# Fused LoRA linear and paged attention: the prologue in another order, with the key rope tables on DVE

## The chip, the core and the metric

One core of a Trainium2 chip runs the whole program in one launch. The metric is the device time of one execution in microseconds, the median of the executions shown. TensorE is PE in the profile (PEld is its weight load), VectorE is DVE, ScalarE is ACT, GpSimd is POOL, and SyncE is SP, which only starts transfers.

## The reference, cut to what matters

Eight sequences of 128 tokens and 512 features go through two residual layers. The first is a linear layer with a LoRA term picked for each sequence; the second is attention with 32 query and 8 key heads of 128 over 512 cached positions, fetched page by page, and the 128 new ones.

```python
x = x + (x @ W.T + b + (x @ A[i]) @ Bm[i] * 2)          # i: the adapter of the sequence
q, k, v = x @ Wq.T, x @ Wk.T, x @ Wv.T
q, k = rope(rmsnorm(q) * q_norm_w, pos), rope(rmsnorm(k) * k_norm_w, pos)   # pos = cache_seqlen + token
k_all, v_all = concat(k_cache[block_table], k), concat(v_cache[block_table], v)
scores = where(valid, q @ k_all.T / sqrt(128), -1e30)    # valid: cached position < cache_seqlen
x = x + (softmax(scores) @ v_all).reshape(...) @ Wo.T
```

All of it is float32. A product is made of three matmuls of a high and a low half (hi·hi, hi·lo, lo·hi); the halves are made by ACT (high) and by DVE or POOL (low = whole − high).

## The kernel before, in words

Every engine has its own instruction list, written out by hand, and executes it in order; the lists meet in semaphores. There are two parts.

**The prologue** makes the first layer for the eight batches and what attention needs. TensorE's list (L572 to L594): warm-up matmuls, `linear(0)` to `linear(3)` (x·W for the first four batches), then for b = 0 to 6: `lora_h(b+1)` (the small product x·A), from the fifth batch on `linear(b+1)`, `transpose_x1(b-1)`, `lora_out(b)`. At b = 5 it adds `project_q(0, 0)`, `project_kv(0, 0)` and `linear(6)`. Then come `transpose_q(0)`, `transpose_k(0)`, `transpose_x1(6)`. `transpose_x1(b)` waits for `add_linear(b)` of DVE (L932), which adds the linear result to x; `linear(b)` waits for the low half of x by DVE (`split_xT`, L852); `transpose_q` waits for q's rope (`rope_q2`, `rope_q3`, L950 to L962) and for the low half of the new v (`split_vnew`, L964).

**The loop** has 64 steps (8 key heads × 8 batches). Step s makes scores, softmax, p·v and the output product of its pair, and beside them projects the next pair.

DVE's list in the prologue: a memset, the indices of the adapters, `split_xT(0)`, the low halves of W, `split_xT(1)`, the page numbers (`quad_pages`, L857), positions and angles (L886 to L901: eight products of 64, the splits of x for batches 2 and 3, then one round of eight instructions of 512 for the sine and one for the cosine), then for b = 0 to 6: `split_xT(b+2)` (batches 4 to 7), `split_x1(b-1)`, `add_linear(b)`. At b = 5 it adds the transpose of the first cached keys (`transpose_cache`), their low half (`cache_lo`), `masks(0..3)` (L903: four permuting copies of the key positions, four masks, a memset), `rope_q2`, `rope_q3`, `split_vnew`. Behind the loop over b come `split_q(0)`, `split_k(0)`, `split_x1(6)` and `masks(4..7)`.

ACT (L758 to L783) makes the high halves, copies the small products (`copy_h`), makes sine and cosine after the angles, and at b = 5 `cache_hi`, a wait for all rope tables, then copies q, k and v out of PSUM and squares them.

POOL (L1199 to L1235) starts the gathers of A (eight), of B (four, then one at a time) and of the cached pages (`gather(0)` to `gather(2)`), makes the low halves of the weights, the rope tables of q and of k (`rope_tables`, L1189, four products of 512 each), the halves of the cached v (`split_v`), the cosine part of q's rope (`rope_q1`), k's rope and norm (`rope_k`, `rms_k`), the norm of q (`rms_q`) and seven index tables for the page gathers of the later heads.

SP (L362 to L392) starts all other transfers in one order: W, x transposed, the weights of q, k and v, then after all gathers of A the rows of x of the first half (L379), after the angles the key positions (L381) and x of batch 6, after the fourth linear result the rows of x of the second half (L386), the first page blocks, and after the low halves of Wq the last transposed x (L390), then the pages of later steps.

Tiles share memory: the angles and sine and cosine lie in `prob` (`flat`), the rope rows in `qk`, so that q can't be copied before all tables are made; the key positions land in a part of `flat` that the angles had used.

Of the kernel before, what the change touches and what calls it, by code (L numbers as in the profile page):

```python
# [20 lines left out]
ALU = mybir.AluOpType  # L21
# [6 lines left out]
P = 128  # L28
B = 8
# [36 lines left out]
def cond_resid_kernel(nc, x, xT, WT, bias, lora_A, lora_B, wqkv, wo, kv, ident, rope_rows, keys, ints, out):  # L66
    with ExitStack() as ctx:
# [121 lines left out]
        key_t = flat[:, B * HALF:B * HALF + L]  # L189
# [3 lines left out]
        squares_0 = [rot2[:, h * D:(h + 1) * D] for h in range(1 + REP)]  # L193
# [22 lines left out]
        a_in = sem("a_in")  # L216
# [20 lines left out]
        pos_permuted = sem("pos_permuted")  # L237
        ones_ready = sem("ones_ready")
# [96 lines left out]
        def _(sp):  # L335
# [57 lines left out]
            sp.wait_ge(lin_done, B)  # L393
            load_wo(0)
# [22 lines left out]
        def _(pe):  # L417
            def lora_h(b):
                pe.wait_ge(xT_in[b], 16)
                if b == 0:  # L420
                    pe.wait_ge(a_in, 16 * B)
# [222 lines left out]
        def _(act):  # L644
# [120 lines left out]
            for b in range(B - 1):  # L765
# [74 lines left out]
        def _(dve):  # L840
# [32 lines left out]
            v.memset(h_all[:], 1.0).then_inc(ones_ready, 1)  # L873
            dve.wait_ge(ints_in, 16)
# [8 lines left out]
            split_xT(1)  # L883
# [4 lines left out]
            for b in range(B):  # L888
                then(v.tensor_scalar(theta[:, b], invf_t, pos[:, b:b + 1], None, ALU.mult))
            for b in range(2, EARLY):  # L890
                split_xT(b)
            for dst, quarter in ((sin_t, 0.0), (cos_t, 0.25)):
                then(v.tensor_scalar(turns, theta, 1 / TWO_PI, quarter, ALU.mult, ALU.add))
                then(v.tensor_scalar(turns, turns, ROUND, None, ALU.add))
                then(v.tensor_scalar(turns, turns, -ROUND, None, ALU.add))
                then(v.scalar_tensor_tensor(out=dst, in0=turns, scalar=-float(C1), in1=theta, op0=ALU.mult, op1=ALU.add))
                then(v.scalar_tensor_tensor(out=dst, in0=turns, scalar=-float(C2), in1=dst, op0=ALU.mult, op1=ALU.add))
# [413 lines left out]
```

## Time and profile before

| | |
|---|---|
| median of 3 runs (lowest, highest) | 1141.64 us (1140.94, 1141.75) |
| the profiled execution | 1141.71 us |
| its span, first to last instruction | 1139.9 us |
| busy: PE, PEld, DVE, ACT, POOL | 99%, 87%, 78%, 71%, 72% of the span |
| mean granted clock of TensorE | 0.995 |
| chain that ended last | PE 94%, DVE 2%, POOL 1%, DMA 1%, ACT 1%, issue 1% |

The shares are means over the prologue and the loop, which have different limits. The chain of work that ended last tells which engine's work the end hangs on; a timeline of one engine lists its instructions in order, with the idle time before each and what ended it; a view of windows gives the busy time and the granted clock of a stretch.

### The profile page before, as it was taken

What the parts mean: (1) busy time and instruction counts of PE and PEld (TensorE: products, weight loads), DVE (VectorE), ACT (ScalarE), POOL (GpSimd) and SP (SyncE); (2) the same over time, 40 slices, a digit from 0 to 9 for tenths busy, and PEclk for the clock granted to TensorE, in tenths of its full rate; (3) what the DMA queues carried; (4) which work ended last, traced back from release to release, by engine and by line L of the source; (5) the groups of instructions that cost most, each with busy time, mean ns of one, the idle gap of its engine ahead of it and who ended that gap; (6) DMA issues with size and microseconds to landing.
All of it is one profiled execution on the core that took longest, in us unless ns stands there. A gap on an engine that the chain in (4) does not pass through costs nothing.

```text
span 1139.9 us, 20010 instructions
## 1 busy us (share of the span) xinstructions
PE 1126.7 (99%) x6663; PEld 992.8 (87%) x6663; DVE 887.2 (78%) x2127; ACT 807.4 (71%) x2098; POOL 815.5 (72%) x1087
## 2 busy tenths in 40 slices
PE   8989999999999999999999999999999999999998
PEld 6578888888888888888888888888888888888887
DVE  6688778777887778777788787787877878777776
ACT  4367777777777777777777777787777777777665
POOL 6767767867777777776787677777677767776752
PEclk9989999999999999999999999999999999999999
DMA  7533314522334321532233232353225323323310
GB/s 241 138 111 93 66 47 112 126 50 66 75 99 105 75 65 47 149 93 48 65 111 99 69 74 67 83 129 75 52 61 148 84 47 75 87 64 73 75 56 29
DMA packets 193103, 97.78 MB, mean 86 GB/s; under 512 B 138468, under 2 KB 175844, under 8 KB 191976
## 3 DMA queue, kind: packets, MB, share of 16 engines
q1 hardware_dynamic: 183128, 62.15, 22.6%
q0 software_dynamic: 9728, 34.08, 10.3%
q8 instruction: 53, 0.87, 0.3%
q14 instruction: 50, 0.41, 0.1%
q10 hardware_dynamic: 144, 0.26, 0.1%
HBM read 77.60 MB, written 18.87 MB: 85 GB/s over the span
## 4 chain that ended last, share of the span: by engine, by line
PE 94%; DVE 2%; POOL 1%; DMA 1%; ACT 1%; issue 1%; SPq 0%; DVEq 0%; POOLq 0%
PE ps_r L329 13%; PE ps_r L330 13%; PE ps_r L331 13%; PE ps_s L561 12%; PE ps_s L329 7%; PE ps_s L330 7%; PE ps_s L331 7%; PE ps_o L329 6%; PE ps_o L331 6%; PE ps_o L330 6%; PE ps_r L482 2%; PE ps_r L487 1%; DMA ring_in<-xT 1%; DMA ring_in<-WT 0%; PE ps_r L445 0%
## 5 line engine op out<-in xcount | busy, mean ns | idle before, releaser
L722 ACT ACTIVATE prob<-prob,neg_max,rs 128x640 f32<-128x640 f32 x256 | 236.4, 924 | 135.1 <-DVE neg_max L997 135.1
L991 DVE CUSTOM_DVE_ANT_0 prob<-ps_s,mask 128x640 f32<-128x640 f32 x256 | 209.2, 817 | 114.4 <-PE ps_s L331 106.9
L1138 POOL TENSOR_SCALAR prob<-prob,inv_sum 128x640 f32<-128x640 f32 x191 | 217.2, 1144 | 51.9 <-DVE inv_sum L1002 49.4
L850 DVE TENSOR_TENSOR pT_lo<-ps_s,pT_hi 128x512 fp32r<-128x512 f32 x252 | 161.7, 684 | 23.6 <-ACT pT_hi L735 23.6
L735 ACT ACTIVATE pT_hi<-ps_s 128x512 fp32r<-128x512 f32 x252 | 137.0, 598 | 43.2 <-PE ps_s L561 43.2
L561 PEld LDWEIGHTS ps_s<-eye,prob 128*128 128x128 f32 x1260 | 145.2, 140 | 17.7 <-issue 0.8
L329 PE MATMUL ps_s<-kT_hi,qT_hi 128*128 128x320 f32 x512 | 158.8, 310 | 0.3 <-DVE qT_lo L850 0.3
L561 PE MATMUL ps_s<-eye,prob 128*128 128x128 f32 x1260 | 158.3, 273 | 0.1
L330 PE MATMUL ps_s<-kT_lo,qT_hi 128*128 128x320 f32 x512 | 158.3, 309 | 0.0
L331 PE MATMUL ps_s<-kT_hi,qT_lo 128*128 128x320 f32 x512 | 158.1, 309 | 0.0
L1142 POOL TENSOR_SCALAR ssb<-ss 128x4 f32<-128x4 f32 x64 | 23.1, 361 | 150.1 <-ACT b_all L695 150.1
L329 PE MATMUL ps_o<-pT_hi,v_hi 128*128 128x512 f32 x252 | 110.1, 437 | 0.0
L329 PEld LDWEIGHTS ps_s<-kT_hi,qT_hi 128*128 128x128 f32 x512 | 96.6, 189 | 6.5 <-issue 0.7
L330 PEld LDWEIGHTS ps_s<-kT_lo,qT_hi 128*128 128x128 f32 x512 | 96.7, 189 | 5.7
L331 PE MATMUL ps_r<-ring,x1T_lo 128*128 128x512 f32 x256 | 101.4, 396 | 0.0
L329 PE MATMUL ps_r<-ring,x1T_hi 128*128 128x512 f32 x256 | 101.0, 395 | 0.0
L330 PE MATMUL ps_r<-ring,x1T_hi 128*128 128x512 f32 x256 | 100.9, 394 | 0.0
L329 PE MATMUL ps_r<-wo_hi,oT_hi 128*128 128x512 f32 x252 | 99.8, 396 | 0.0
L1120 POOL DMA_INDIRECT kv_raw<-kv,idx x64 | 71.5, 1117 | 39.5 <-POOL v_lo L1133 36.6
L330 PE MATMUL ps_r<-wo_lo,oT_hi 128*128 128x512 f32 x252 | 99.7, 395 | 0.0
L331 PE MATMUL ps_r<-wo_hi,oT_lo 128*128 128x512 f32 x252 | 99.5, 395 | 0.0
L331 PE MATMUL ps_o<-pT_hi,v_lo 128*128 128x512 f32 x252 | 99.3, 394 | 0.0
(211 smaller groups left out, 3041.1 us busy)
## 6 DMA issues: line engine op xcount, KB each, us to landing
k_bounce<-kv_raw SPq DMA_DIRECT2D x64, 256.0 KB, 2.6
k_blocks<-k_bounce SPq DMA_DIRECT2D x256, 64.0 KB, 4.2
ring_in<-wqkv SPq DMA_DIRECT2D x8, 1024.0 KB, 7.5
ring_in<-wo SPq DMA_DIRECT2D x8, 1024.0 KB, 6.5
wkv_raw<-wqkv SPq DMA_DIRECT2D x8, 512.0 KB, 5.6
out<-acc SPq DMA_DIRECT2D x7, 256.0 KB, 2.7
ring_in<-WT SPq DMA_DIRECT2D x4, 256.0 KB, 4.7
acc<-x SPq DMA_DIRECT2D x1, 1024.0 KB, 5.5
```

Of the source, the lines that this page charges most:

```text
L329: pe.matmul(o, w_hi, m_hi, start=first, stop=False)
L330: pe.matmul(o, w_hi, m_lo, start=False, stop=False)
L331: return pe.matmul(o, w_lo, m_hi, start=False, stop=last)
L482: mm = pe.transpose(ps_r[:, PROJ_KV, h * P:(h + 1) * P], rot[:, h * D:(h + 1) * D], eye[:])
L561: mm = pe.transpose(ps_s[:, t % 4, h * P:(h + 1) * P], prob[:, h, t * P:(t + 1) * P], eye[:])
L722: nc.scalar.activation(prob[:, h], prob[:, h], ACT.Exp, scale=rs[:, b % 2, h:h + 1], bias=neg_max[:, h:h + 1], accum_out=row_sum[:, h:h + ...
L735: nc.scalar.activation(pT_tiles[t][0], ps_s[:, t % 4], ACT.Copy).then_inc(p_hi, 1)
L850: return v.tensor_tensor(dst, whole, hi.bitcast(F32), ALU.subtract)
L991: v.tensor_tensor_reduce(out=prob[:, h].rearrange("p (a n) -> p a n", a=2), in0=ps_s[:, 2 * (h % 2):2 * (h % 2) + 2, 0:NH], in1=mask[:, b] ...
L1120: q.indirect_dma_start(out=kv_raw[:, s % 2].rearrange("p t n -> p (t n)"), out_offset=None, in_=kv_quads, in_offset=bass.IndirectOffsetOnA ...
L1138: q.tensor_scalar(prob[:, h], prob[:, h], inv_sum[:, h:h + 1], 1.0, ALU.mult, ALU.mult).then_inc(prob_pool, 1)
L1142: q.tensor_scalar(ssb[:, 0:REP], ss[:, b % 2, 0:REP], D * EPS, 1.0, ALU.add, ALU.mult).then_inc(ss_q_biased, 1)
```

## The change

Nothing in the loop is computed in another way. In the prologue:

- DVE splits x of batches 1 to 3 in a row, ahead of the page numbers. The angles are one product of 512, and one round brings them into the range for both sine and cosine.
- The key positions are loaded on SP ahead of the weights, into `rot`; the four permuting copies stand ahead of the first addition. The masks stand in pairs behind additions 1, 2, 4 and 5, and one memset for all batches stands at the start.
- The rope tables of k are made by DVE (`key_tables`), behind the fifth addition. At b = 5 the cosine product of q (`rope_q1`) is DVE's too, and the rope and `split_vnew` stand ahead of `transpose_cache` and `cache_lo`. The scratch of the squares is moved to `flat`, and two waits for the squares are dropped.
- ACT copies and squares q, k and v ahead of `cache_hi`.
- POOL starts the gathers of A in three groups, with those of B between; k's rope and norms follow `split_v`, ahead of the last gather of B and `gather(2)`; the index tables stand at the end of the first step of the loop.
- A's gathers have a semaphore each; SP's load of the first rows of x waits for the fourth. SP's first load of Wo also waits for the masks.

```diff
-        key_t = flat[:, B * HALF:B * HALF + L]
+        key_t = rot[:, 0:L]
-        squares_0 = [rot2[:, h * D:(h + 1) * D] for h in range(1 + REP)]
+        squares_0 = [flat[:, 2 * HID + h * D:2 * HID + (h + 1) * D] for h in range(1 + REP)]
...
@@ SP
+            sp.dma_start(key_t, keys).then_inc(keys_in, 16)
             load_wq(0)
             load_wkv(0)
-            sp.wait_ge(a_in, 16 * B)
+            sp.wait_ge(a_in[EARLY - 1], 16)
             sp.dma_start(acc[:, 0:EARLY], x[0:EARLY].rearrange("b t n -> t b n")).then_inc(x_in[0], 16)
             sp.wait_ge(angles_ready, 1)
-            sp.dma_start(key_t, keys).then_inc(keys_in, 16)
...
             sp.wait_ge(lin_done, B)
+            sp.wait_ge(masks_ready, 1 + B)
             load_wo(0)
@@ ACT
                 if b == B - 3:
-                    cache_hi(0, 0)
                     act.wait_ge(table_step, TABLE_STEPS)
                     copy_q(0)
                     copy_kv(0, 0)
                     square_k(0, 0, squares_0)
                     square_q(0, 0, range(REP), squares_0)
+                    cache_hi(0, 0)
@@ DVE
             v.memset(h_all[:], 1.0).then_inc(ones_ready, 1)
+            v.memset(mask[:, :, L:NKEY], 0.0).then_inc(masks_ready, 1)
...
-            split_xT(1)
+            for b in range(1, EARLY):
+                split_xT(b)
             quad_pages()
...
-            for b in range(B):
-                then(v.tensor_scalar(theta[:, b], invf_t, pos[:, b:b + 1], None, ALU.mult))
-            for b in range(2, EARLY):
-                split_xT(b)
-            for dst, quarter in ((sin_t, 0.0), (cos_t, 0.25)):
...
+            then(v.tensor_tensor(theta, invf_t[:, None, :].to_broadcast([P, B, HALF]), pos[:, :, None].to_broadcast([P, B, HALF]), ALU.mult))
+            then(v.tensor_scalar(turns, theta, 1 / TWO_PI, None, ALU.mult))
+            then(v.tensor_scalar(turns, turns, ROUND, None, ALU.add))
+            then(v.tensor_scalar(turns, turns, -ROUND, None, ALU.add))
+            for part_of_turn in (C1, C2, C3):
+                then(v.scalar_tensor_tensor(out=theta, in0=turns, scalar=-float(part_of_turn), in1=theta, op0=ALU.mult, op1=ALU.add))
+            then(v.tensor_scalar(turns, theta, float(np.pi / 2), -TWO_PI, ALU.is_gt, ALU.mult))
+            then(v.scalar_tensor_tensor(out=cos_t, in0=turns, scalar=float(np.pi / 2), in1=theta, op0=ALU.add, op1=ALU.add))
+            then(v.tensor_scalar(sin_t, theta, PI_IN, -PI_IN, ALU.min, ALU.max))
+            then(v.tensor_scalar(cos_t, cos_t, PI_IN, -PI_IN, ALU.min, ALU.max))
             v.memset(minus_half[:], -0.5).then_inc(angles_ready, 1)
...
+            def rope_q1(b):
+                dve.wait_ge(q_copied, 1)
+                dve.wait_ge(table_step, TABLE_STEPS)
+                v.tensor_tensor(heads(rot), heads(qk), cos_q[:, b:b + 1].to_broadcast([P, REP, D]), ALU.mult).then_inc(q_cos, 1)
...
+            def key_tables():
+                per_b = lambda n: n[:, None, :].to_broadcast([P, B, HALF])
+                dve.wait_ge(table_step, 3)
+                dve.wait_ge(sincos_ready, 2)
+                v.tensor_tensor(cos_k[:, :, 0:HALF], cos_t, per_b(kw_t[:, 0:HALF]), ALU.mult).then_inc(table_step, 1)
...
+            permute_keys()
             for b in range(B - 1):
...
                 add_linear(b)
+                if b < 2:
+                    masks((2 * b, 2 * b + 1))
                 if b == 2:
                     split_wq_0()
                     split_wkv(0)
+                if b == 4:
+                    key_tables()
+                if b in (3, 4):
+                    masks((2 * b - 2, 2 * b - 1))
                 if b == B - 3:
-                    transpose_cache(0, 0)
-                    cache_lo(0, 0)
-                    masks(range(0, B // 2))
+                    rope_q1(0)
                     rope_q2(0, 0)
                     rope_q3(0)
                     split_vnew(0, 0)
+                    transpose_cache(0, 0)
+                    cache_lo(0, 0)
...
-            masks(range(B // 2, B))
@@ POOL
+            gather_A(range(0, 4))
+            gather_B(0)
+            gather_B(1)
+            gather_A(range(4, 6))
+            gather_B(2)
+            gather_B(3)
+            gather_A(range(6, 8))
...
             gather(1)
             gather_B(6)
-            rope_tables((cos_k, sin_k), kw_t, minus_w_t[:, 1], EARLY + 3)
             split_v(0, 0)
             pool.wait_ge(vc_ready, 2)
+            pool.wait_ge(table_step, TABLE_STEPS)
+            rope_k(0, 0)
+            pool.wait_ge(angles_ready, 1)
+            rms_k(0, 0)
+            gather_B(7)
+            rms_q(0, 0)
             pool.wait_ge(k_out[0], 16)
             gather(2)
-            gather_B(7)
-            rope_q1(0, 0)
...
+                    if s == 0:
+                        for n in range(1, HK):
+                            q.tensor_scalar(idx[:, n], idx_f[:], float(n * PAGES * QUADS), 1.0, ALU.add, ALU.mult).then_inc(idx_step, 1)
```

## Rows read from the trace of the kernel before

**Rows 1.** Windows of the prologue and of the loop: busy by engine, granted clock.
```profile
core 0: us, PE busy (x) PEld busy (x) DVE busy (x) ACT busy (x) POOL busy (x), PEclk, DMA share, GB/s
...
0.00:80.00 80.00, 70.50 (x345) 52.74 (x346) 56.41 (x122) 36.03 (x80) 55.42 (x70) 0.94 0.52 160
200.00:400.00 200.00, 200.00 (x1197) 178.12 (x1196) 157.80 (x382) 147.99 (x388) 146.04 (x196) 1.00 0.35 85
```

**Rows 2.** TensorE's timeline: start, us, instruction, [idle before it and releaser].
```profile
15.21 0.50 PE L329 MATMUL ps_r<-wo_hi,pT_hi 128*128 128x512 f32 x1 [2.11 <-DVE pT_lo L850]
...
22.54 1.05 PE L423 MATMUL ps_o<-acc,prob 128*16 128x128 f32 x8
...
26.42 0.66 PE L452 MATMUL ps_s<-eye,acc 128*128 128x128 f32 x4
...
29.52 0.66 PE L452 MATMUL ps_s<-eye,acc 128*128 128x128 f32 x4 [0.41 <-DVE acc L936]
...
59.91 1.11 PE L482 MATMUL ps_r<-eye,rot 128*128 128x128 f32 x4 [5.28 <-DVE v_lo L850]
...
62.53 0.61 PE L329 MATMUL ps_s<-kT_hi,qT_hi 128*128 128x320 f32 x1 [0.31 <-DVE qT_lo L850]
```

**Rows 3.** Windows of two stretches at a low granted clock.
```profile
16.50:19.80 3.30, 3.30 (x9) 2.56 (x8) 3.13 (x6) 2.69 (x6) 2.69 (x3) 0.51 0.12 37
...
59.90:64.25 4.35, 4.03 (x15) 3.39 (x16) 3.36 (x7) 2.65 (x4) 2.96 (x8) 0.50 0.00 0
```

**Rows 4.** DVE's timeline, page numbers to the end of an angle round.
```profile
9.76 0.18 DVE L859 TENSOR_TENSOR table_diff<-small_f 128x24 f32<-128x24 f32 x1
...
11.94 2.49 DVE L889 TENSOR_SCALAR prob<-qk,pos 128x64 f32<-128x64 f32 x8
14.46 1.29 DVE L850 TENSOR_TENSOR pT_lo<-acc,pT_hi 128x512 fp32r<-128x512 f32 x2
15.67 0.55 DVE L893 TENSOR_SCALAR prob<-prob 128x512 f32<-128x512 f32 x1
...
19.41 0.43 DVE L899 TENSOR_SCALAR prob<-prob 128x512 f32<-128x512 f32 x1
```

**Rows 5.** ACT's timeline: high halves of x, weight splits, the last x.
```profile
9.80 1.34 ACT L678 ACTIVATE pT_hi<-acc 128x512 fp32r<-128x512 f32 x2 [0.68 <-DMA acc<-xT]
...
18.06 1.13 ACT L662 ACTIVATE wkv_hi<-wkv_raw 128x512 fp32r<-128x512 f32 x2
...
47.02 0.63 ACT L678 ACTIVATE pT_hi<-ring_in 128x512 fp32r<-128x512 f32 x1 [3.60 <-DMA ring_in<-xT]
```

**Rows 6.** DVE's timeline from the split of the last x.
```profile
47.69 1.80 DVE L850 TENSOR_TENSOR pT_lo<-ring_in,pT_hi 128x512 fp32r<-128x512 f32 x1 [4.64 <-ACT pT_hi L678]
...
53.01 2.42 DVE L907 COPY ring_in<-prob 128x128 f32<-128x128 f32 x4
55.46 2.21 DVE L911 TENSOR_SCALAR mask<-ring_in,small_f 128x512 bf16<-128x512 f32 x4
...
58.10 0.43 DVE L956 TENSOR_TENSOR rot<-qk,sin_q 128x256 f32<-128x256 f32 x1
...
61.69 0.69 DVE L850 TENSOR_TENSOR qT_lo<-ps_r,qT_hi 128x512 fp32r<-128x512 f32 x1 [0.64 <-ACT qT_hi L714]
```

**Rows 7.** POOL's timeline around the second stop and in the first step.
```profile
47.65 1.29 POOL L1133 TENSOR_TENSOR v_lo<-kv_raw,v_hi 128x512 fp32r<-128x512 f32 x1
...
52.93 1.29 POOL L1176 TENSOR_TENSOR rot<-qk,cos_q 128x512 f32<-128x512 f32 x1 [1.37 <-ACT qk L690]
...
59.41 1.96 POOL L1235 TENSOR_SCALAR idx<-idx_f 128x8 int32<-128x8 f32 x7
...
81.04 0.20 POOL L1142 TENSOR_SCALAR ssb<-ss 128x4 f32<-128x4 f32 x1 [2.25 <-ACT b_all L695]
```

**Rows 8.** SP's timeline: the second half of x's rows, the last x.
```profile
36.71 1.76 SPq L386 DMA_DIRECT2D acc<-x  x4
...
40.66 2.02 SPq L390 DMA_DIRECT2D ring_in<-xT  x1
```

More of the change, by code:

```diff
@@ L215, in cond_resid_kernel @@
         bias_in = sem("bias_in")
-        a_in = sem("a_in")
+        a_in = [sem(f"a_in{b}") for b in range(B)]
         b_in = [sem(f"b_in{slot}") for slot in range(NB)]
@@ L887, in _ @@
             dve.wait_ge(consts_in, 32)
-            for b in range(B):
-                then(v.tensor_scalar(theta[:, b], invf_t, pos[:, b:b + 1], None, ALU.mult))
-            for b in range(2, EARLY):
-                split_xT(b)
-            for dst, quarter in ((sin_t, 0.0), (cos_t, 0.25)):
[L893 to L897, printed above, removed]
-                then(v.scalar_tensor_tensor(out=dst, in0=turns, scalar=-float(C3), in1=dst, op0=ALU.mult, op1=ALU.add))
-                then(v.tensor_scalar(dst, dst, quarter * TWO_PI, None, ALU.add))
-                then(v.tensor_scalar(dst, dst, PI_IN, -PI_IN, ALU.min, ALU.max))
@@ new lines, in _, with permute_keys @@
+            then(v.tensor_scalar(sin_t, theta, PI_IN, -PI_IN, ALU.min, ALU.max))
+            then(v.tensor_scalar(cos_t, cos_t, PI_IN, -PI_IN, ALU.min, ALU.max))
+            v.memset(minus_half[:], -0.5).then_inc(angles_ready, 1)
+            def permute_keys():
+                dve.wait_ge(keys_in, 16)
+                for t in range(CT):
+                    v.tensor_copy(key_pos[:, t * P:(t + 1) * P].rearrange("p (i t r) -> p i t r", i=PGRP, t=CT),
+                                  key_t.rearrange("p (t i r q) -> p i t r q", t=CT, i=PGRP, q=CT)[:, :, :, :, t]).then_inc(pos_permuted, 1)
@@ L910, in masks @@
+            def masks(batches):
+                dve.wait_ge(pos_permuted, CT)
                 for b in batches:
-                    then(v.tensor_scalar(mask[:, b, 0:L], key_pos, seq_f[:, b:b + 1], MASKED, ALU.is_ge, ALU.mult))
-                then(v.memset(mask[:, batches[0]:batches[-1] + 1, L:NKEY], 0.0))
+                    v.tensor_scalar(mask[:, b, 0:L], key_pos, seq_f[:, b:b + 1], MASKED, ALU.is_ge, ALU.mult).then_inc(masks_ready, 1)
             def split_wq_0():
@@ L989, in maximum @@
                     dve.wait_ge(rs_q_ready, s + 1)
+                if s == 0 and h == 0:
+                    dve.wait_ge(masks_ready, 1 + B)
                 dve.wait_ge(scores_done, s * REP + h + 1)
@@ L1121, in gather, with gather_A @@
                                      in_offset=bass.IndirectOffsetOnAxis(ap=idx[:, s // B, s % B:s % B + 1], axis=0)).then_inc(kv_in[s % 2], 16)
+            def gather_A(batches):
+                for b in batches:
+                    q.indirect_dma_start(out=a_b[:, b].rearrange("p t r -> p (t r)"), out_offset=None, in_=lora_A,
+                                         in_offset=bass.IndirectOffsetOnAxis(ap=a_idx[:, b:b + 1], axis=0)).then_inc(a_in[b], 16)
             def gather_B(b):
@@ L1199, in _ @@
             pool.wait_ge(idx_ready, 1)
-            for b in range(B):
-                q.indirect_dma_start(out=a_b[:, b].rearrange("p t r -> p (t r)"), out_offset=None, in_=lora_A,
-                                     in_offset=bass.IndirectOffsetOnAxis(ap=a_idx[:, b:b + 1], axis=0)).then_inc(a_in, 16)
-            for b in range(NB):
-                gather_B(b)
+            gather_A(range(0, 4))
[5 more added lines that the diff above has]
+            gather_A(range(6, 8))
             pool.wait_ge(kv_idx_ready, 1)
```

25 lines of the change are left out of this document (6 added, 19 removed).

## The prediction, made before the result was known

> **What bounds the kernel now.** I read the windows first. From 200 to 400 us TensorE is busy all the time at the full clock; in the first 80 us it is busy for 70.5 and its mean clock is 0.94 [rows 1]. The change touches only what runs before the attention loop and one POOL job in its first step, so at most what those 80 us lose can be had. The second view is TensorE's timeline. It stops twice: 2.11 us before the third linear, released by DVE's low half of x, and 5.28 us before the first transposes of q, released by DVE's low half of v; between them is one wait of 0.41 us [rows 2]. Third, the granted clock: after each of the two stops there is a stretch at 0.51 and 0.50, the lower of the two levels, 1.2 GHz, of 3.3 and 4.35 us [rows 3]. One such stretch costs half its length, 1.6 and 2.2 us. All of it is 2.1 + 1.6 + 0.4 + 5.3 + 2.2 = 11.6 us, the ceiling of any gain here.
>
> Why DVE is late shows in its own timeline. For the first stop: between its second and third low half of x it makes the page numbers and the angles, from 9.76 to 14.46 [rows 4]; ACT had the high halves 2 and 3 by 11.14 [rows 5]. For the second: after the fifth batch DVE does four permuting copies and four masks from 53.01, and starts on q's rope only at 58.10, 5.09 us later [rows 6]. Yet right before that stretch it had stood idle 4.64 us, waiting for the last x [rows 6].
>
> **First stop.** With the splits of x in one row, the fourth ends at about 11.14 + 0.69 = 11.85 (two take 1.29 [rows 4]), and the third linear needs only the third split, at about 11.2, where it could start at 15.21 − 2.11 = 13.1. So the stop goes whole, and the slow stretch behind it with it: linears 3 and 4 end 2.1 + 1.6 = 3.7 earlier, and the first small product, at 22.54 now [rows 2], starts at 18.8.
>
> **What is late next: the first addition.** The first transposes of x1 come 3.88 us after that product (26.42 − 22.54 [rows 2]): due at 22.7. They need the first addition, which DVE now does behind the angles and the four permuting copies. From 11.85: page numbers and positions 2.18 (9.76 to 11.94), one product of 512 instead of eight of 64 (0.69 against 2.49), turns and three subtractions 3.74 (15.67 to 19.41), then a wrap, one sum and two clamps for about 2.1: 20.6 [rows 4]. The copies at their 2.35 [rows 6] bring 22.95, the addition 0.65: 23.6. TensorE waits 0.9 us, 2.8 us ahead of before. At the second transposes it had waited 0.41 [rows 2]; DVE's two masks, 0.55 each [rows 6], lie in the time in which it waited for ACT, so most of the 0.41 comes back. I carry **3.2 us** from here to the fourth batch. Bounds: 2.8 (nothing comes back) and 3.7 (the addition is not late).
>
> **Loads and queues that are passed.** The keys now go out on SP before the weights of q: 256 KB ahead of 1024. ACT ends its weight splits at 19.2 [rows 5]; a quarter more bytes could make that some 1 to 2 us later, and its next work, the first small copy, is due at 18.8 + 1 = 19.8. A loss of up to 1 us is in the range, half of it hidden behind the late addition. The wait for the fourth A gather instead of the eighth lets x of the first half go out earlier, so the first addition isn't held by it. On POOL the gathers of B pass those of A for batches 4 to 7, which are read many us later. SP's new wait for the masks stands before the first Wo load, which waits for the eighth linear anyway. POOL's third page gather and its last B gather move behind k's rope and norms; both are read in the attention loop. The seven index tables (1.96 us) move to the end of the first step, where POOL stands idle 2.25 [rows 7]: nothing, and without that cover it would be POOL's next rms_q that is late, by as much as sticks out, up to 1.96.
>
> **Second stop.** What starts the tail is the last x, which SP asks for behind the x rows of the second half; those wait for the fourth linear's result (SP at 36.71), and the load lands with ACT's start at 47.02 [rows 5, 8]. All of it moves by 3.2: 43.8. Before that, in DVE's hole of 4.64, stand the four key tables (4 × 0.69 = 2.8) and two masks (1.1), together 3.9: hidden. Masks 2 to 5 lie in waits for ACT. From the landing to the first scores it took 62.53 − 47.02 = 15.5 us. Out of it go the 5.09 of copies and masks, and 0.64 of waiting for the high half of q [rows 6], since the transposes of q no longer run at the end of DVE's list; in comes the cosine product from POOL, 0.69. The tail is then 10.5, the scores start at 54.3, 8.2 us earlier. TensorE's own work would allow q's transposes at 59.91 − 5.28 − 3.2 = 51.4; the rope is done near 49 (0.64 of ACT, seven DVE pieces of 0.3 to 0.86), so the 5.28 us go, and 1 to 2 us of shorter waits stay, for the seventh addition and the low half of q. POOL's rope of k and its norms take less than the 5.2 us from the end of its cosine product at 54.2 to 59.41 [rows 7], so k is ready by about 51. From 62.53 to 64.25 the clock was at 0.50 [rows 3]: another 0.9 us, if it doesn't fall again.
>
> In the tail I leave the split of 1.80 us as it is, where its equals take 0.69: it began at 47.69, while POOL's low half of v ran from 47.65 to 48.94 [rows 6, 7], and it ended 0.55 us after that. POOL will be elsewhere then, but DVE's rope will run beside POOL's rope of k, so I keep 1.1 us for one such meeting. The Trainium skill (SBUF — State Buffer, Who interferes with whom) says that a DVE instruction with two SBUF inputs and a GpSimd instruction that reads SBUF take turns at a shared port, the second blocked until the first ends; the row agrees (1.80 against 0.69), and the rule speaks against moving the key tables, whose products have two such inputs, to DVE. By it the tables would meet POOL's low half of v once, 1.3 us more in the hole: 5.2 against 4.64, and the sum would lose 0.6.
>
> **The sum.** 8.2 + 0.9 = 9.1 us, of the profiled execution: its span of 1139.9 becomes 1130.8, and with the 1.8 us that lie around the span (1141.71 − 1139.9) **1132.6 us**. The profiled run stands within 0.1 us of the median of the three, so the same number holds against it. The loop behind is TensorE-bound [rows 1] and passes the gain on.
>
> **Rivals.**
> 1. *The clock falls again.* The stops left are 0.9 us and 1 to 2 us; stops of 2.11 and 5.28 brought the low level, the 0.41 one did not [rows 2, 3]. Nothing between them is shown. One slow stretch costs 1.6: 1134.2. Chance 0.15.
> 2. *The rope is not "as soon as projected".* DVE's rope stands behind the split of the last x, ACT's copy of q too. If that load lands at 47.0 as now (its packets queue behind the page blocks and a page gather), 3.2 us are lost: 1135.8. For it: it took 6.3 us from issue, 2.0 of it in issuing [rows 8]. Against: all that stands before it moves with it. Chance 0.10.
> 3. *DVE and POOL meet more often*, as the split of 1.80 us did: rope against rope, key tables against the halves of v. Two more meetings at 1.1 on the tail: 1134.8. Against it: the tables have the hole of 4.64 around them [rows 6]. Chance 0.08.
> 4. *Slower: the holes are not where the work is put.* DVE becomes the bound from the first addition to the seventh: all that was added there lies on TensorE's path, copies 2.35, eight masks 4.4, tables 2.8, rope 0.7: 10.2 us. Each addition then stops TensorE for over a us, and three slow stretches of 1.6 are added. 10.2 + 4.8 − 11.6 = 3.4: 1145.1. It decides from the point at which the stops between additions are as long as the 2.11 that brought the low clock. Against it: DVE's holes in this stretch, 4.64 before one split alone. Chance 0.04.
>
> **Chances.** The forecast has 0.60, with its own range of 1130.4 (no meeting, no late addition) to 1133.8 (late weights). The remaining 0.03 is a loss that I don't see, ending near no change. The range reaches down to 1130.4 and up to 1135.8, taking in rivals 1 to 3. A measurement of this kernel tells about 0.2% from no change, 2.3 us: faster 0.93, same 0.03, slower 0.04.
>
> **What would show it.** After: no stop before the third linear and no slow stretch near 17 us; the first small product near 18.8; a wait of about 0.9 before the first transposes of x1, released by DVE's addition; the last x landing near 43.8; key tables and masks before it on DVE; no stop before q's transposes; scores near 54. The prediction is wrong if the clock shows a slow stretch in the first 60 us, if the stop before q's transposes stays, released by q's copy or the split of the last x, or if TensorE waits anywhere behind the first scores.

## The result and the profile after

Over twelve executions the median is 1135.53 us (1131.98 to 1141.27), against 1141.55 us (1139.69 to 1142.5) for the kernel before: a ratio of 0.9953, 95% interval 0.9935 to 0.997. That is faster, as forecast, but by 5.4 us instead of 9.1 (the medians lie 6.0 apart); the ratio, on the 1141.64 us of the first table, gives 1136.3 us, outside the range of 1130.4 to 1135.8.

The twelve do not scatter evenly. Six have a mean granted clock of 0.998 to 1.0 and took 1131.98 to 1133.81 us; six have 0.993 to 0.995 and took 1137.24 to 1141.27 us; nothing lies between. The means of the two groups are 6.1 us apart, and the median is the middle between them, a time that no execution took: the first group took what was forecast (1132.6), the second did not. The profiled execution is the shortest of the second kind: 1137.24 us, span 1135.4 us, so the rows of this kernel show that kind.

TensorE's timeline of the kernel after (start, us, instruction, in brackets the idle time before it and what ended it; code lines of the new kernel are shifted by a few):

```profile
18.86 1.05 PE L424 MATMUL ps_o<-acc,prob 128*16 128x128 f32 x8
...
24.19 0.66 PE L453 MATMUL ps_s<-eye,acc 128*128 128x128 f32 x4 [1.38 <-DVE acc L938]
...
57.94 0.66 PE L453 MATMUL ps_s<-eye,acc 128*128 128x128 f32 x4 [0.62 <-DVE acc L938]
58.72 0.39 PE L330 MATMUL ps_s<-kT_hi,qT_hi 128*128 128x320 f32 x1
```

The stop before the third linear [rows 2] is gone: the small product that started at 22.54 starts at 18.86. The stop of 5.28 us before the transposes of q is gone as well. In their place stand a new wait of 1.38 us before the first transposes of x1 and one of 0.62 us for the seventh addition. Two such short waits can't eat the missing time. The windows show what does (columns: stretch, then us and the busy time of each engine, granted clock, DMA share, GB/s):

```profile
core 0: us, PE busy (x) PEld busy (x) DVE busy (x) ACT busy (x) POOL busy (x), PEclk, DMA share, GB/s
21.80:25.20 3.40, 2.02 (x14) 1.36 (x14) 1.76 (x3) 2.31 (x5) 2.77 (x6) 1.00 0.84 221
25.20:28.60 3.40, 3.40 (x13) 1.53 (x12) 3.40 (x5) 0.65 (x3) 3.24 (x4) 0.52 0.44 155
28.60:32.00 3.40, 3.40 (x10) 1.31 (x9) 2.54 (x6) 1.12 (x2) 1.68 (x2) 0.50 0.12 27
32.00:35.50 3.50, 3.50 (x11) 2.48 (x10) 3.35 (x4) 0.79 (x2) 1.67 (x2) 0.50 0.00 0
35.50:39.00 3.50, 3.50 (x17) 2.19 (x17) 0.86 (x3) 0.60 (x1) 3.50 (x3) 0.99 0.00 0
59.00:64.00 5.00, 4.84 (x26) 4.04 (x25) 4.32 (x10) 4.05 (x7) 4.04 (x5) 1.00 0.35 107
```

Behind the new wait TensorE is busy without a break, and at the lower level, 1.2 GHz, for 10.3 us. At half speed that costs 5.1 us. Before, the low stretch behind the first stop was 3.3 us long [rows 3]. The second one, behind the start of the scores [rows 3], is gone: 59 to 64 us has clock 1.00.

Who releases the wait stands in the chain of work that ended last (start, us, what):

```profile
11.04 6.29 DMA prob<-lora_A,a_idx
...
17.35 6.07 DMA acc<-x
...
23.44 0.70 DVE acc L938
```

The fourth gather of A took 6.29 us to land, SP then asked for the x rows of the first half, and these took another 6.07. DVE had finished its copies 2.2 us before and stood idle, as its timeline shows:

```profile
20.43 0.37 DVE L908 COPY ring_in<-rot 128x128 f32<-128x128 f32 x1
...
20.61 0.63 DVE L908 COPY ring_in<-rot 128x128 f32<-128x128 f32 x3
23.44 0.69 DVE L938 TENSOR_TENSOR acc<-ps_s,acc 128x512 f32<-128x512 f32 x1 [2.21 <-DMA acc<-x]
...
44.96 0.68 DVE L1055 TENSOR_TENSOR cos_k<-prob,qk 128x512 f32<-128x512 f32 x1
...
46.77 0.69 DVE L1058 TENSOR_TENSOR sin_k<-prob,qk 128x512 f32<-128x512 f32 x1
47.37 0.88 DVE L914 TENSOR_SCALAR mask<-ring_in,small_f 128x512 bf16<-128x512 f32 x2
49.46 0.69 DVE L851 TENSOR_TENSOR pT_lo<-ring_in,pT_hi 128x512 fp32r<-128x512 f32 x1 [1.22 <-ACT pT_hi L679]
...
51.27 0.68 DVE L955 TENSOR_TENSOR rot<-qk,cos_q 128x512 f32<-128x512 f32 x1
```

The same list shows the parts that went as planned: the key tables at 0.68 to 0.69 each (44.96 to 47.37), two masks at 0.88 behind them, all before the last x, and q's rope from 51.27. The last x itself lands late; SP and ACT:

```profile
17.35 0.39 SPq L381 DMA_DIRECT2D acc<-x  x1
...
42.70 3.81 SPq L391 DMA_DIRECT2D ring_in<-xT  x1
```

```profile
48.80 0.63 ACT L679 ACTIVATE pT_hi<-ring_in 128x512 fp32r<-128x512 f32 x1 [3.38 <-DMA ring_in<-xT]
```

It lands at 48.80, where 43.8 was forecast: 5.0 us, about the price of the low clock. The delay is there before the load starts: SP asks for it at 42.70, in *e1* below, where the clock stays up in this stretch, at 37.58. From its landing to the first scores (58.72) it takes 9.9 us, where 10.5 was forecast. The account closes: 5.0 − 0.6 = 4.4 late at the scores, and the span came out 4.6 above the forecast (1135.4 against 1130.8).

### The profile page after: what moved, and what is told of

Read it like the earlier page. It is cut to its first block, busy times and chain, and to the rows that moved or that the text cites. A ratio compares the mean times of both kernels' runs of the same rounds, so it can differ in the third digit from the quotient of the medians.

```text
span 1135.4 us, 20003 instructions
## 1 busy us (share of the span) xinstructions
PE 1127.2 (99%) x6663; PEld 991.7 (87%) x6663; DVE 884.4 (78%) x2118; ACT 807.4 (71%) x2098; POOL 807.8 (71%) x1082
## 3 DMA queue, kind: packets, MB, share of 16 engines
q0 software_dynamic: 9728, 34.08, 10.5%
## 4 chain that ended last, share of the span: by engine, by line
PE 94%; DMA 2%; POOL 2%; DVE 1%; issue 1%; ACT 0%; SPq 0%; DVEq 0%; POOLq 0%
PE ps_r L330 13%; PE ps_r L331 13%; PE ps_r L332 13%; PE ps_s L562 12%; PE ps_s L330 7%; PE ps_s L331 7%; PE ps_s L332 7%; PE ps_o L330 6%; PE ps_o L332 6%; PE ps_o L331 6%; PE ps_r L483 2%; PE ps_r L488 1%; DMA prob<-lora_A,a_idx 1%; DMA ring_in<-xT 1%; DMA acc<-x 1%
## 5 line engine op out<-in xcount | busy, mean ns | idle before, releaser
L331 PE MATMUL ps_o<-pT_lo,v_hi 128*128 128x512 f32 x252 | 98.9, 392 | 0.0
```

The costliest lines, as they stand in the source:

```text
L331: pe.matmul(o, w_hi, m_lo, start=False, stop=False)
```

## The experiments

**Is it the wait for x, and through the clock?** The theory: the wait of 1.38 us lies among small products, the clock falls behind it, and the kernel loses 5 us or more in the executions where it does. The rivals: the wait costs only itself; or the low clock there has another cause. Four variations of the kernel after.

*e1_x_no_wait* takes away the order between the gathers of A and the x rows:

```diff
-            sp.wait_ge(a_in[EARLY - 1], 16)
             sp.dma_start(acc[:, 0:EARLY], ...)
```

> Theory (the clock): in the changed kernel the first rows of x are asked for only when the fourth gather of A has landed (17.35 us) and land at 23.4, so TensorE waits 1.38 us before the first transposes of x1, in a stretch of small products, and in most executions its granted clock then falls to the lower level for about 10 us; that costs 4 us and more. Here SP asks for these rows right behind the weights of k and v, without the wait. The rows should land near 21.5, the wait before the first transposes be under 0.4 us, the clock be 1.00 in all executions and the time 1131 to 1133 us. Rival A (the load of the last x and DVE's tail are what is late, the low clock is not what costs): the time stays near 1136 with the same spread from 1132 to 1141. Rival B (the rows compete with the weights of q, k and v): the weight splits of ACT start a us or more later than 16.6 and the time is above 1134 at the full clock.

Measured: 1133.28 us (1132.2 to 1134.02), ratio 0.9927 [0.9914, 0.9941]; clock 0.998 to 1.0 in all five. The x rows went out at 9.49, TensorE did not wait before the first transposes, the last x landed at 43.86 and the scores started at 53.65:

```profile
22.55 0.66 PE L452 MATMUL ps_s<-eye,acc 128*128 128x128 f32 x4
```

The time is 0.3 us above what was expected, and the clock not 1.00 in all five: in the profiled execution it is 0.55 from 53.5 to 57 us, behind waits of 0.54 and 0.20 us at the end of the prologue.

*e2_x0_apart* loads x of batch 0 by itself, ahead of all that:

```diff
-            sp.wait_ge(a_in[EARLY - 1], 16)
-            sp.dma_start(acc[:, 0:EARLY], x[0:EARLY]...).then_inc(x_in[0], 16)
+            sp.dma_start(acc[:, 0], x[0]).then_inc(x0_in, 16)
+            sp.dma_start(acc[:, 1:EARLY], x[1:EARLY]...).then_inc(x_in[0], 16)
```

> As the run without the wait, but the rows of the first batch are a transfer of 256 KB of their own, ahead of the other three batches. The clock theory: these rows land near 19.5, no wait before the first transposes at all, clock 1.00 in all executions, 1130.5 to 1132.5 us. If it equals the run without the wait, the remaining wait there cost nothing. Rival A: 1136 with the spread kept. Rival B: above 1134 at the full clock.

Measured: 1132.21 us (1132.0 to 1133.88), ratio 0.9924 [0.991, 0.9938]; clock 1.0 in four of five. The windows that were at 0.52 and 0.50 in the kernel after:

```profile
25.20:28.60 3.40, 2.76 (x15) 1.40 (x14) 3.40 (x4) 1.69 (x5) 3.24 (x4) 1.00 0.39 126
28.60:32.00 3.40, 3.10 (x14) 2.51 (x15) 3.40 (x7) 0.60 (x2) 1.38 (x3) 1.00 0.08 21
32.00:35.50 3.50, 3.50 (x19) 2.11 (x18) 2.88 (x5) 1.50 (x3) 3.50 (x3) 1.00 0.26 66
```

The full clock in all of them. The waits left in this stretch, 0.41 and 0.53 us, did not bring the low level.

*e3_filler* keeps the late x, but gives TensorE six matmuls to do while it waits, whose results are not read:

```diff
+                if b == 1:
+                    for n in range(6):
+                        pe.matmul(x1T_bank[0], lw_hi[:, 0, 0:P], lw_hi[:, 0], start=True, stop=True)
                 if b:
                     transpose_x1(b - 1)
```

> The changed kernel with six more matmuls of 512 columns (1.4 us) whose result nobody reads, put where TensorE waits for the first addition, ahead of the first transposes of x1. Loads and waits stay as they are. The clock theory: the engine is not idle there, the clock stays at 1.00 in all executions, and the time is that of the fast-clock executions of the changed kernel, 1132 to 1134 us, though 1.4 us of work were added. Rival A (loads and DVE's tail, not the clock): 1136 or more, spread kept. Rival C (the low clock comes of the small products behind the wait, not of the wait): the low stretch near 25 us is there in most executions and the time is 1136 to 1139.

Measured: 1134.29 us (1132.81 to 1134.76), ratio 0.9934 [0.9921, 0.9948]; clock 0.998 to 1.0. TensorE's timeline, DVE's, and a window:

```profile
22.66 1.66 PE L586 MATMUL ps_s<-wo_hi 128*128 128x512 f32 x6
24.16 0.60 PE L453 MATMUL ps_s<-eye,acc 128*128 128x128 f32 x4
```

```profile
22.47 0.69 DVE L941 TENSOR_TENSOR acc<-ps_s,acc 128x512 f32<-128x512 f32 x1 [0.72 <-DMA acc<-x]
```

```profile
25.20:28.60 3.40, 3.40 (x18) 1.59 (x17) 3.18 (x5) 1.57 (x4) 3.24 (x4) 1.00 0.39 125
28.60:32.00 3.40, 3.40 (x19) 2.67 (x18) 3.40 (x6) 0.79 (x2) 1.57 (x2) 1.00 0.08 19
```

This run separates the idle time from the lateness. The first transposes start at 24.16, as late as in the kernel after (24.19), but TensorE is not idle before them, and the clock stays at 1.00 through the windows that had 0.52 and 0.50. On the same chip the median is 1.0 us above that of *e1*, which has neither the late start nor the fillers, and no execution reaches the 1137.24 us and more of the second group. So most of what that group loses is lost to the clock, not to the late start. By the ratios *e3* gets back 0.0019 (0.9953 to 0.9934) of the 0.0026 that *e1* gets (0.9953 to 0.9927); the intervals overlap, so this share is rough. In *e3*'s profiled execution another part of the rest is a wait of 1.62 us for the seventh addition, with a clock of 0.71 and 0.77 from 53.5 to 60 us.

One thing this trace does not show: that the clock would have fallen without the fillers. With the same loads x landed at 22.47 here, 0.97 earlier than in the kernel after (23.44); the addition was done at 23.16, and TensorE, through with its small products at 22.66, would have waited about 0.5 us, an estimate from these rows. For the fillers' part in it only the five times speak: none has a mean clock under 0.998, where six of twelve had 0.993 to 0.995. At even odds five in a row have a chance of 1 in 32.

*e4_x_later* makes the wait longer (`a_in[EARLY + 1]` in place of `a_in[EARLY - 1]`).

> The first rows of x wait for the sixth gather of A in place of the fourth (issued 5 us later, 11.04 to 16.05): they should land 3 to 5 us later and TensorE's wait grow from 1.4 to 4 to 6 us. The clock theory: the low stretch near 25 us in every execution, the good ones near 1132 gone, time 1139 to 1143. Rival A (not this wait): under 2 us more than the changed kernel.

Measured: 1138.4 us (1136.89 to 1140.49, eight executions), ratio 0.9974 [0.9963, 0.9984]; clock 0.994 to 0.997 in all of them. TensorE waits 2.27 us and then has the lower level until 39 us:

```profile
25.10 0.92 PE L453 MATMUL ps_s<-eye,acc 128*128 128x128 f32 x4 [2.27 <-DVE acc L938]
```

```profile
25.20:28.60 3.40, 3.40 (x10) 1.38 (x11) 3.23 (x4) 0.60 (x1) 3.24 (x4) 0.52 0.37 131
35.50:39.00 3.50, 3.50 (x9) 2.71 (x9) 1.77 (x1) 0.03 (x1) 3.50 (x3) 0.50 0.00 0
```

The x rows went out only 1.3 us later than in the kernel after (18.65 against 17.35), where 3 to 5 were expected, so the wait grew by 0.9 us alone and the time stayed just under the expected 1139 to 1143. The ratios differ by 0.0021, 2.4 us, mostly because no execution escaped the low clock: the longer executions of the kernel after (1137.24 to 1141.27) took as long as these. The mean clock was low in eight of eight here, in six of twelve there. This run and the three before it were on one chip, so the full clock of those three is not the chip's doing.

**What are the parts worth?** In each of the next kernels one part is undone, starting from e2, whose x comes early. Their first runs were on another chip than e2's. e2 itself was run once more on a third chip, together with two of them:

> The kernel with the x of batch 0 loaded by itself ahead of the A gathers, once more, on the chip on which the next two run, so that each part of the change can be weighed on one chip. If the part-by-part runs of the other chip may be read against the first run of this kernel, it comes again at 1132 to 1133.5 us, clock 0.998 to 1.0. If that chip was a lucky one, at 1134 to 1136.

Measured: 1132.67 us (1132.2 to 1134.83), ratio 0.9922 [0.9908, 0.9936]. So 0.9922 to 0.9924 is what the parts are held against.

*p1_splits_late* puts the eight angle products and the splits of x 2 and 3 back where they were.

```diff
-            for b in range(1, EARLY):
-                split_xT(b)
+            split_xT(1)
             quad_pages()
...
-            then(v.tensor_tensor(theta, ...))
+            for b in range(B):
+                then(v.tensor_scalar(theta[:, b], invf_t, pos[:, b:b + 1], None, ALU.mult))
+            for b in range(2, EARLY):
+                split_xT(b)
```

> From the kernel with the first batch's rows apart (1132.2 us), one part undone: the angles' eight products of 64 are back, and the splits of x for batches 2 and 3 stand behind them. By the prediction's first step the stop of 2.1 us before the third linear and the slow stretch behind it (1.6 us) come back: 3.7 us, less up to 0.6 because the first addition is then no longer what TensorE waits for: 1135.3 to 1136.2. Rival: the first stop was only hidden time, since DVE is late anyway at the first addition: under 1.5 us.

Measured: 1135.66 us (1133.56 to 1138.71), ratio 0.9949 [0.9934, 0.9965]. The first stop is back, nearly as it was [rows 2], and one of 1.34 us follows:

```profile
15.17 0.49 PE L331 MATMUL ps_r<-wo_hi,pT_hi 128*128 128x512 f32 x1 [2.06 <-DVE pT_lo L852]
...
30.41 0.66 PE L454 MATMUL ps_s<-eye,acc 128*128 128x128 f32 x4 [1.34 <-DVE acc L943]
```

By the ratios this part is worth 0.9949 − 0.9923 = 0.0026, 3.0 us; 3.7 were forecast. The intervals of the two ratios overlap a little, so the size is rough. The wait of 1.34 us, too, is followed by the lower level: 0.50 from 33 to 36 us, and full again after 36.

*p2_masks_late* puts the permuting copies and all masks behind the sixth addition and the last split, as before the change.

```diff
-            permute_keys()
...
-                if b < 2:
-                    masks((2 * b, 2 * b + 1))
...
+                    permute_keys()
+                    masks(range(0, B // 2))
...
             split_x1(B - 2)
+            masks(range(B // 2, B))
```

> From the same kernel: the four permuting copies and the first four masks stand ahead of q's rope again, the other four behind the sixth batch's split. Copies and masks took 3.2 us in all (1.1 and four of 0.49) without a meeting and 5.1 with one, all on DVE's list between the last x and the seventh addition; off go the 0.5 of waiting before the fifth linear. Expected 3 to 5 us more plus 1 to 2 for a clock that falls in the longer stop: 1136 to 1138.5. Rival (the rope has 2 us of slack under TensorE's own work, so the masks were hidden anyway): under 2 us more.

Measured: 1136.73 us (1134.57 to 1137.18), ratio 0.9957 [0.9945, 0.9969]. DVE and TensorE:

```profile
45.28 1.23 DVE L909 COPY ring_in<-rot 128x128 f32<-128x128 f32 x4
46.55 1.88 DVE L915 TENSOR_SCALAR mask<-ring_in,small_f 128x512 bf16<-128x512 f32 x4
```

```profile
52.77 0.37 PE L489 MATMUL ps_r<-eye,rot 128*128 128x128 f32 x1 [1.27 <-ACT h_all L688]
54.72 1.11 PE L454 MATMUL ps_s<-eye,acc 128*128 128x128 f32 x4 [1.58 <-DVE acc L941]
```

Copies and masks take 3.1 us on DVE ahead of the rope, and further down k's transpose and the seventh addition hold TensorE for 1.27 and 1.58 us (the addition starts at 53.98, in *e2* at 51.90); the first scores behind them take 0.61 us in place of 0.39 (the clock was 0.50 from 53.5 to 57).

*p3_tables_pool* makes the key tables on POOL again, in four products behind the tables of q.

> From the same kernel: the four rope tables of k are made by POOL again, ahead of the halves of the cached v. POOL was idle for 7.6 us before k's rope in the changed kernel, and the tables take 5.1 there; DVE loses 4.3 us of work (two of its four tables met POOL) in a stretch in which it had no idle time left. Theory (the move to DVE is worth nothing once the masks are in the holes): 1131 to 1132.5, the same or a little less. Rival (the move is what lets the copy of q, which waits for all tables, start early): POOL ends the tables later than the copy of q could start, the tail begins later, 1133.5 or more.

Measured: 1136.68 us (1136.04 to 1137.16), ratio 0.9959 [0.9946, 0.9972]. The theory missed: it had this part as nearly free. But the trace had a wait of 1.08 us before `linear(4)` as well, upstream of the edit, so the two kernels were run once more side by side:

> The key tables made on POOL, as before the change, once more and beside the kernel without that edit. Theory: the tables on POOL cost on DVE too, since masks that run beside POOL's two-input work are stretched (two masks took 4.66 us), and the last x comes later: 3 to 5 us above the kernel beside it, with waits ahead of linear 4 or before the seventh addition and a low clock behind them. Rival: the wait of 1.08 us before linear 4, which is upstream of the tables, was a chance of the first run; then the two are within 1.5 us of each other.

Measured: 1136.33 us (1135.79 to 1137.02) beside 1132.67. The two don't overlap: 3.7 us, for four products that POOL had time for. DVE, ACT and POOL:

```profile
39.70 6.66 DVE L915 TENSOR_SCALAR mask<-ring_in,small_f 128x512 bf16<-128x512 f32 x2
46.28 1.77 DVE L852 TENSOR_TENSOR pT_lo<-ring_in,pT_hi 128x512 fp32r<-128x512 f32 x1
```

```profile
43.89 0.64 ACT L680 ACTIVATE pT_hi<-ring_in 128x512 fp32r<-128x512 f32 x1 [3.73 <-DMA ring_in<-xT]
```

```profile
40.26 1.28 POOL L1218 TENSOR_TENSOR cos_k<-prob,qk 128x512 f32<-128x512 f32 x1
...
43.97 1.31 POOL L1222 TENSOR_TENSOR sin_k<-prob,qk 128x512 f32<-128x512 f32 x1
```

```profile
53.66 0.33 PE L489 MATMUL ps_r<-eye,rot 128*128 128x128 f32 x1 [1.27 <-ACT h_all L688]
55.61 1.12 PE L454 MATMUL ps_s<-eye,acc 128*128 128x128 f32 x4 [1.62 <-DVE acc L941]
```

Two masks that take 0.87 us alone take 6.66 beside the four products of POOL, which take no longer than usual (1.28 to 1.31). The first of the two takes 5.91 of it. The high half of the last x is ready at 44.53 (43.89 + 0.64), but DVE gets to the split only at 46.28, 1.8 us later than in *e2* (44.49), and takes 1.77 for it where it took 0.68 there, beside POOL's low half of v (46.15 to 47.50). TensorE waits 1.27 and 1.62 us further down. This time the wait before `linear(4)` was 0.55, as in *e2*'s first run, and the loss was the same, so that wait is not what costs. In this execution the meetings make the split late, by 2.9 us at its end. That they are the whole of the 3.7 us is not shown: in the first run's profiled execution the masks took 4.66 us and were over before the last x landed, at 46.86, so there the split waited for the load; and *e2*'s own second profiled execution, 1134.83 us, has a wait of 1.62 us for the seventh addition too, behind a last x that landed at 45.20.

The Trainium skill (SBUF — State Buffer, Who interferes with whom) says that a DVE instruction in a mode that uses two ports and a GpSimd instruction contend for one pair of ports, and that the one that comes second waits for the whole of the other. The rows agree that the masks are held up beside POOL's products. They also show DVE as the one that waits, for four products in a row (40.26 to 45.28), though the record of the first mask begins at 39.70, before the first of them.

*p4_cache_first* puts the cache's transpose, its low half and ACT's `cache_hi` ahead of q's rope and of the copies of q, k and v.

> From the same kernel: the transpose and the halves of the first cached keys stand ahead of q's copy and rope again. The same work on DVE, and it is DVE's list that the seventh addition and the scores wait for: the rope would end 2.4 us later, about when TensorE needs it (51.3). Theory: 1132 to 1133, no more than 1 us lost. Rival (rope as soon as projected is a main part of the gain): 1134.5 or more.

Measured: 1134.89 us (1133.93 to 1136.83), ratio 0.9944 [0.9932, 0.9956], above what the theory had. Once more, beside e2:

> The copies and splits of the first cache page back ahead of the copies of q and k on ACT, and ahead of the rope's end on DVE, once more and beside the kernel without that edit. Theory: POOL's chain for k starts about 3 us later, so k's transpose and the first maximum are late: 1.5 to 3 us above the kernel beside it, with its clock near 1.0. Rival: covered by TensorE's other work, within 1 us.

Measured: 1134.8 us (1133.39 to 1137.48) beside 1132.67. The medians are 2.1 us apart, though single executions overlap. ACT and TensorE:

```profile
47.61 0.63 ACT L712 ACTIVATE kT_hi<-k_turned 128x512 fp32r<-128x512 f32 x1 [5.22 <-DVE k_turned L980]
...
48.62 0.27 ACT L702 ACTIVATE qk<-ps_r 128x128 f32<-128x128 f32 x1
```

```profile
53.37 0.30 PE L489 MATMUL ps_r<-eye,rot 128*128 128x128 f32 x1 [1.03 <-POOL rot L1193]
```

ACT stands idle until 47.61, waiting for the transposed cache, and the copies of q and k are behind that wait in its list. In e2 k's copy came at 46.04, right behind its product; here it comes at 48.62, POOL starts k's rope on it, and TensorE waits 1.03 us for the result. This is what the rope "as soon as projected" is worth, and it runs through ACT's copies and POOL's rope of k, not through DVE's rope of q alone.

**A version that beats both.** In e2 two masks behind the second addition met POOL's low halves of the weights and took 2.70 us, and `linear(4)` waited 0.53 us for the split behind them (1.07 in the profiled execution of its second run). *b1_masks_apart* is e2 with the masks moved:

```diff
-                if b < 2:
-                    masks((2 * b, 2 * b + 1))
+                if b == 0:
+                    masks((0, 1))
...
                 if b in (3, 4):
-                    masks((2 * b - 2, 2 * b - 1))
+                    masks((2 * b - 4, 2 * b - 3))
...
             split_x1(B - 2)
+            masks((6, 7))
```

> The kernel with the x of batch 0 by itself, and no masks behind the second addition, where two took 2.70 us beside POOL's low halves: masks 2 and 3 go behind the fourth addition, 4 and 5 behind the key tables, 6 and 7 behind the last split before the attention loop. Theory that the meeting cost a wait: the wait of 0.53 us before linear 4 goes, the last x lands about 0.5 us earlier, 1131.4 to 1132.2 us. Rival: the meeting moves to whatever DVE does next beside POOL, and the time stays within 0.4 us of the kernel beside it, or the last two masks delay the first maximum and it is up to 1 us slower.

Measured: 1131.09 us (1131.05 to 1131.21, four executions), ratio 0.991 [0.9894, 0.9925], clock 1.0 in all. These are TensorE's waits of more than 0.2 us from 12 to 66 us:

```profile
25.63 0.66 PE L454 MATMUL ps_s<-eye,acc 128*128 128x128 f32 x4 [0.41 <-DVE acc L941]
...
51.71 0.66 PE L454 MATMUL ps_s<-eye,acc 128*128 128x128 f32 x4 [0.26 <-DVE acc L941]
52.84 0.39 PE L331 MATMUL ps_s<-kT_hi,qT_hi 128*128 128x320 f32 x1 [0.47 <-DVE qT_lo L852]
```

The wait before `linear(4)` is gone, the last x lands at 42.16 instead of 43.33, and the scores start at 52.84. It is 1.6 us below e2 on the same chip, somewhat more than expected, and the four executions lie within 0.2 us. How much of that is the moved masks and how much an earlier last x of its own is open: from SP's request to ACT's start that load took 5.4 us here (36.77 to 42.16), 5.9 and 6.9 in *e2*'s two profiled executions and 3.6 in that of *p4_again*. Masks 2 and 3 still met POOL's tables (2.97 us behind the fourth addition), where DVE had the time.

## Why the prediction was wrong

**The step that failed** is this sentence: "The wait for the fourth A gather instead of the eighth lets x of the first half go out earlier, so the first addition isn't held by it." It says "earlier" and no number. In the kernel before, the rows went out at 18.71 (SP's timeline) and landed 5.5 us later (the page's DMA issues), at 24.2, 1.4 us ahead of the addition at 25.62. With x in time the addition of the new kernel starts at 21.75 to 21.79 (e1, e2), 3.8 us earlier; the rows went out only 1.36 us earlier and landed at 23.4. The slack was used up, and the addition came 1.7 us late; against the start that the prediction gave it, 22.95, it was 0.5 late, and TensorE waited 1.38 us for an addition that x held up, instead of 0.9 for one that the copies hold up. That one gather of A took 6.29 us to land belongs to the same step: the chain of gather and x was never added up against the new due time. Where it is cut (e1, e2), the fifteen executions take 1132.0 to 1134.8 us; where it stands, only those in which the clock stayed up do.

**The size that failed behind it.** The clock falling again was named as a rival with a chance of 0.15, and priced at 1.6 us, half of the 3.3 us stretch of rows 3. The stretch behind the new wait was 10.3 us long and cost 5.1, and with it the prediction's own sign of being wrong, a slow stretch in the first 60 us, came true. The low stretches of rows 3 ended after 3.3 and 4.35 us; this one, in a phase of small products, transposes and short linears, lasted through most of it. The length of a stretch was taken as a price that can be carried from one place to another, and it couldn't. Rival 2 was priced near the measured time (1135.8), but by a last x that is late on its own; here the last x was late because TensorE was. In small it does happen: in *e2*'s second profiled execution SP asked for the last x 0.9 us later than in the first (38.34 against 37.42), and it landed 1.9 us later (45.20 against 43.33). The prediction also said that nothing between 0.41 and 2.11 us is shown; the 1.38 of the profiled execution lies in between, and the low level followed it. Nor does the length alone decide, as two executions with the same wait at the same place show. These are `linear(4)` and the window behind it, in *e2_again* first, then in *p3_tables_pool*:

```profile
29.51 0.50 PE L331 MATMUL ps_s<-wo_hi,pT_hi 128*128 128x512 f32 x1 [1.07 <-DVE pT_lo L852]
28.60:32.00 3.40, 2.49 (x11) 2.04 (x12) 3.40 (x6) 0.66 (x2) 2.35 (x3) 1.00 0.17 52
```

```profile
29.19 0.50 PE L331 MATMUL ps_s<-wo_hi,pT_hi 128*128 128x512 f32 x1 [1.08 <-DVE pT_lo L852]
28.60:32.00 3.40, 2.81 (x7) 2.20 (x8) 3.40 (x6) 0.34 (x1) 2.05 (x2) 0.65 0.19 50
```

The same holds of shorter waits: 0.53 and 0.21 us at the end of the prologue left the clock at 1.00 from 53.5 to 57 in *e2*, while 0.54 and 0.20 were followed by 0.55 in *e1*.

**What held.**
- First stop: gone, small product at 18.86 (forecast 18.8). Undone, it costs 3.0 us (p1), forecast 3.7.
- The late first addition: right place, wrong reason. A wait of 0.9 us was forecast here, for the copies. They were taken at 2.35 us and took 1.0 (0.37 and 0.63), so with x in time there is no wait at this place (e1, e2).
- Second stop: gone, tail 9.9 (after) and 10.2 us (e2: 53.51 − 43.33), forecast 10.5. Part of this nearness is luck: the 1.1 us that the forecast kept for one meeting was not needed, since the split of the last x took 0.69 (49.46), so other terms were 0.5 to 0.8 longer than forecast. Last x at 43.33 and 43.86 in e2 and e1, forecast 43.8; scores at 53.5 to 53.7, forecast 54.3.
- Key tables and masks in DVE's hole: no cost in the kernel after. That the tables can meet POOL's low half of v, the rule of the Trainium skill that the prediction weighed (SBUF — State Buffer, Who interferes with whom), showed in e2, where one table took 1.77 us while POOL made that half; in the kernel after the four took 0.68 to 0.69. What it cost there no run isolates; the split of the last x began at 44.49, when its high half had been ready since 43.97, so it is 0.5 us at most at that point. The meeting is stronger the other way, which the prediction didn't ask: left on POOL, the tables stretch DVE's masks, and the kernel is 3.7 us slower (p3).
- Keys ahead of the weights: up to 1 us was allowed for; no wait of TensorE is put down to the weights in this stretch.
- The sum: with x in time, medians of 1132.2 to 1133.3 us, against 1132.6 forecast. With two masks moved away from POOL's low halves (b1), 1131.1, 1.5 us less.

The four parts, each undone from e2, cost 3.0, 3.9 (0.9957 − 0.9923 of 1141.6), 3.7 and 2.1 us: 12.7, more than the 9 us of e2's whole gain. They aren't additive: leaving out any one brings back a wait of more than a us. That the low stretches behind such waits are counted each time is the likely reason; no run takes out two parts at once.

**What stays open**: what is different in the six executions of the kernel after whose clock stayed up. The one profiled has the low stretch; whether x landed earlier in the others, or the same wait had no such end, can't be read. Both are possible by the traces: with the same loads x landed 0.97 us earlier in *e3*'s profiled execution, and waits of the same length had both ends. So that the late x leads to the wait, and the wait to the low clock, is shown by taking the wait away and by lengthening it, and filling it points the same way; which waits of about a us the clock outlasts is not.

## What to carry to other kernels

When a change moves a consumer forward by some us, list every input of that consumer and add up its own chain (issue, landing, next issue, landing) against the new due time; "earlier than before" isn't enough when the consumer moves further than the input does. A wait of one to two us of TensorE should not be priced by its length: behind one of 1.38 us the clock stayed at 1.2 GHz for 10.3 us, behind one of 1.34 us at another place (p1) for about 3. A few matmuls whose results nobody reads (e3) can fill such a wait; there the transposes behind them started when they had started without them. And a mask or copy of DVE that takes 0.4 us alone is worth placing by what POOL does at that moment.

## What the runs showed of the hardware

- After a wait of 1.38 us TensorE was granted 0.52 and 0.50 for 10.3 us though it was busy without a break; after one of 2.27 us (e4) about 0.50 for 13.8 us. With six matmuls of other work in that place (1.66 us, e3) it was granted 1.00, though x was 0.97 us earlier there. Of two waits of 1.07 and 1.08 us before `linear(4)`, one left the clock at 1.00 (e2's second run), the other was followed by 0.50 from 30 to 33 us (p3's first run). Waits of 1.62 us in the tail (e2's second run, e3) were followed by a mean of 0.83 from 50 to 60.
- Two DVE masks (128x512 f32 to bf16, one tensor input) took 0.87 us alone and up to 6.66 us beside POOL's products, which themselves took 1.28 to 1.31; one mask was held for 5.91 us, over four of them. Tables on DVE (two tensor inputs) took 0.68 alone and 1.77 beside POOL's low half of v.
- A gather of A took 6.29 us to land while the weight loads ran, and x rows issued behind it 6.07 us.
